# A two-layer graph network kernel: 64-row products on halves of TensorE, no placing transfers, new engine orders and a new beginning

## The chip, the cores and the metric

The kernel runs on one core of a Trainium2 chip. The metric is device time in microseconds (us) of one execution; the time of a kernel is the median over its runs. One further execution was taken by the hardware profiler, and all rows below are from that one.

## The reference, cut to what matters

There are 128 graphs of 64 nodes with 384 features, and a 0/1 adjacency matrix for each graph. Two layers follow each other, each ahead of it a layer norm and a ReLU, each added to its input.

```python
h = jnp.maximum(_layernorm(x, axis=-1), 0.0)
# layer 0, per graph
att = (h @ W1.T + b1) @ (h @ W2.T + b2).T / 28.0
fusion_att = softmax(where(adj == 0, NEG, softmax(where(adj == 0, NEG, att)) * prior))
no_self_att = softmax(where(adj == 1, NEG, att))
g_x1 = fusion_att @ h @ W3.T + b3
x = x + g_x1 + no_self_att @ g_x1 @ W4.T + b4
h = jnp.maximum(_layernorm(x, axis=-1), 0.0)
# layer 1, per graph
ctx = adj @ (h @ Wadj.T + badj) / deg + adj.T @ (h @ Wrev.T + brev) / rdeg + h @ Wself.T + bself
x = x + ctx + relation terms that depend on the degrees alone
```

Here `fusion_att` and `no_self_att` are called F and A. The kernel multiplies the small matrices first: it forms F h and (A F) h per graph, and then multiplies these by W3 and by the product W4 W3 (`W34T`). In layer 1 it forms adj h and adj.T h first (the neighbour sums), and then multiplies by Wadj and Wrev.

## The kernel before

**Tiles and turns.** A tile is 128 rows, that is two graphs of 64 nodes; a turn takes four tiles, and there are 16 turns. Two turns lie in the body of a hardware loop, so the orders written out by hand are those of one turn `t`, with parts of turn `n = t+1` and `m = t+2` in it. All engines run their own list in order and meet at semaphores. Float32 precision is kept by splitting operands into two float16 parts, high and low: `hn`, `h2n` (natural layout, rows on partitions), `hTp`, `h2Tp` (transposed by DMA), `yz_hi`/`yz_lo` (products), `fa_hi`/`fa_lo` (F and A F, times 1024). A product of split operands is three matmuls (`three`).

**TensorE (PE), order of a turn.** `yz_job` (the F products, lhsT is h, the moving operand is F or A F); `t_job` of the next turn, chunk 0 (scores' left operand, weights `G`); `x1_job` of the four tiles (18 matmuls each, `W3T` and `W34T`); `t_job` chunks 1 and 2; `agg_job` for tiles 0 and 1 (neighbour sums, layer 1); `drow_job` and `att_job` of the next turn (degrees, scores); `adj_job(0)`, `rev_job(0)`; `agg_job` for tiles 2 and 3; then self, adj and rev products of the other tiles, and among them `fT_job` and `af_job` of the next turn (transposes of F and A, and the product A F). `att_job` is 24 float32 matmuls; those of graph 0 write 64 columns to partitions 0 to 63, those of graph 1 to 64 to 127, in turn, so they stand on halves of TensorE's columns; the trace shows two records for each.

**Placing.** TensorE takes a contraction of 128 rows in `yz_job` and `agg_job`, although a graph has 64: for graph g the tile `h_parts[:, .., g]` holds the high half of h on the 64 partitions of that graph and the low half on the other 64, and F or the adjacency stands on all 128 partitions twice, so that one matmul adds the high and the low part. `h_parts` and `h2_parts` are filled by DMAs (`place_half`, `place`) issued by SyncE (SP): 4 per turn for `h_parts`, 8 for `h2_parts`. PE waits for `h_placed` ahead of the F products and for `h2_placed` ahead of the neighbour sums.

**The other engines.** ScalarE (ACT) makes the high parts and the norms, VectorE (DVE) the low parts, the statistics, the softmax and the residual sums, GpSimd (POOL) `rstd` (a power), the low part of h (`low_h`), `hT` (`join_hT`, high plus low) and `x + bias` (`add_bias`). After each `x1_job` DVE runs `residual0(t, i)`: sum, statistics, `ve`; POOL makes `rstd`, DVE `nmr` (`norm1_shift`), ACT two passes `norm1` (high part, and full), DVE `split_h2`.

**The beginning.** Before turn 0 the weights' products G = W1'W2 and W34 are formed in float32, and each group of weights gets a power-of-two scale from its largest entry: DVE's `absmax`, a transpose and a spreading matmul on PE (`transpose_largest`, `spread_largest`), then a short chain on DVE (`largest`, `at_least_tiny`, `powers`). All of it, the three layer-1 weights too, stands ahead of the first turn in DVE's and ACT's lists.

## Time and profile before

| | |
|---|---|
| median of 3 runs (lowest to highest) | 814.9 us (814.69 to 815.11) |
| time of the profiled execution | 815.7 us, of which the span of instructions is 813.7 us |
| instructions in the span | 15860 |
| PE busy, matmuls | 740.2 us, 91% |
| PE weight loads (PEld) | 467.9 us, 58% |
| DVE busy | 662.4 us, 81% |
| ACT busy | 359.1 us, 44% |
| POOL busy | 264.9 us, 33% |
| DMA queue, share of 16 engines | 47.0% |

A matmul's row starts when it starts and ends with its modelled end, so a row's duration holds the way through the array too and successive rows overlap; the cost of one matmul in a stream is the distance of two starts. "Idle before" is the time that an engine stood still ahead of an instruction, with the releaser that ended it.

### The profile page before, as it was taken

What the parts mean: (1) busy time and instruction counts of PE and PEld (TensorE: products, weight loads), DVE (VectorE), ACT (ScalarE), POOL (GpSimd) and SP (SyncE); (2) the same over time, 40 slices, a digit from 0 to 9 for tenths busy, and PEclk for the clock granted to TensorE, in tenths of its full rate; (3) what the DMA queues carried; (4) which work ended last, traced back from release to release, by engine and by line L of the source; (5) the groups of instructions that cost most, each with busy time, mean ns of one, the idle gap of its engine ahead of it and who ended that gap; (6) DMA issues with size and microseconds to landing.
All of it is one profiled execution on the core that took longest, in us unless ns stands there. A gap on an engine that the chain in (4) does not pass through costs nothing.

```text
span 813.7 us, 15860 instructions
## 1 busy us (share of the span) xinstructions
PE 740.2 (91%) x5669; PEld 467.9 (58%) x5669; DVE 662.4 (81%) x1498; ACT 359.1 (44%) x590; POOL 264.9 (33%) x273
## 2 busy tenths in 40 slices
PE   6849898989989898998989899998989999898978
PEld 4434565656556565655656565665656566565645
DVE  5688978888797888889797888979788897977754
ACT  4353536343453635345363534436363443635230
POOL 1332515143351505225160523525051342504010
PEclk8959999999999999999999999999999999999989
DMA  9524463635445373544537354443735354443131
GB/s 335 136 52 114 91 173 78 163 84 133 109 95 157 77 181 74 125 119 90 145 77 192 76 121 114 98 134 77 193 77 130 102 112 121 86 107 78 41 77 40
DMA packets 157083, 93.29 MB, mean 115 GB/s; under 512 B 102208, under 2 KB 151680, under 8 KB 157056
## 3 DMA queue, kind: packets, MB, share of 16 engines
q1 hardware_dynamic: 157056, 92.93, 47.0%
q8 instruction: 17, 0.28, 0.1%
q14 instruction: 10, 0.08, 0.0%
HBM read 30.77 MB, written 12.58 MB: 53 GB/s over the span
## 4 chain that ended last, share of the span: by engine, by line
issue 57%; POOL 25%; PE 10%; DVE 5%; ACT 1%; DMA 1%; POOLq 0%; SPq 0%; DVEq 0%
POOL x L473 9%; PE bank L1048 7%; POOL hn L465 6%; POOL hT L484 5%; POOL rstd L455 5%; PE bank L1121 1%; PE bank L1240 1%; DVE x L744 1%; DVE yz_lo L857 1%; DVE st L747 1%; DVE st L689 0%; DVE nmr L757 0%; DMA x<-in_w 0%; ACT hn L540 0%; ACT yz_hi L625 0%
## 5 line engine op out<-in xcount | busy, mean ns | idle before, releaser
L455 POOL TENSOR_TENSOR rstd<-ve,minus_half 128x1 f32<-128x1 f32 (+1 forms) x80 | 66.7, 834 | 472.9 <-DVE ve L752 417.5
L569 ACT ACTIVATE h2n<-x,nmr,rstd 128x384 f16<-128x384 f32 x64 | 45.2, 707 | 175.9 <-DVE nmr L757 175.9
L1121 PE MATMUL bank<-WselfT_hi,h2Tp 128*128 128x384 f16 x384 | 101.9, 327 | 0.0
L1048 PE MATMUL bank<-hTp,G_hi 128*128 128x512 f16 x288 | 87.7, 387 | 1.9 <-DMA hTp<-hn 1.9
L473 POOL TENSOR_TENSOR x<-xin,bias 128x384 f32<-128x384 f32 x64 | 82.9, 1323 | 5.4 <-DVE bias L1007 5.4
L1048 PE MATMUL bank<-WadjT_hi,yz_hi 128*128 128x384 f16 x192 | 63.3, 330 | 19.3 <-DVE yz_lo L857 19.3
L757 DVE SCALAR_TENSOR_TENSOR nmr<-mv,rstd 128x1 f32<-128x1 f32 x64 | 53.4, 835 | 29.1 <-POOL rstd L455 29.1
L465 POOL TENSOR_TENSOR hn<-h,hn 128x384 f16<-128x384 f32 x64 | 59.1, 955 | 41.4 <-ACT hn L540 41.4
L857 DVE SCALAR_TENSOR_TENSOR yz_lo<-bank,yz_hi 128x512 f16<-128x512 f32 x96 | 60.3, 684 | 14.8 <-ACT yz_hi L625 14.8
L849 DVE SCALAR_TENSOR_TENSOR yz_lo<-bank,yz_hi 128x512 f16<-128x512 f32 x96 | 58.9, 683 | 9.6 <-ACT yz_hi L609 9.6
L1048 PE MATMUL bank<-WadjT_hi,yz_lo 128*128 128x384 f16 x192 | 63.2, 329 | 0.0
L1048 PE MATMUL bank<-WadjT_lo,yz_hi 128*128 128x384 f16 x192 | 63.2, 329 | 0.0
L1048 PE MATMUL bank<-W3T_hi,yz_hi 128*128 128x384 f16 x192 | 62.6, 326 | 0.4 <-DVE yz_lo L849 0.4
L1048 PE MATMUL bank<-WrevT_hi,yz_hi 128*128 128x384 f16 x192 | 62.8, 327 | 0.0
L1048 PE MATMUL bank<-WrevT_lo,yz_hi 128*128 128x384 f16 x192 | 62.8, 327 | 0.0
L1048 PE MATMUL bank<-WrevT_hi,yz_lo 128*128 128x384 f16 x192 | 62.7, 326 | 0.0
L1048 PE MATMUL bank<-W3T_lo,yz_hi 128*128 128x384 f16 x192 | 62.6, 326 | 0.0
L1048 PE MATMUL bank<-W3T_hi,yz_lo 128*128 128x384 f16 x192 | 62.6, 326 | 0.0
L1048 PE MATMUL bank<-W34T_hi,yz_hi 128*128 128x384 f16 x192 | 62.6, 326 | 0.0
L1048 PE MATMUL bank<-W34T_lo,yz_hi 128*128 128x384 f16 x192 | 62.6, 326 | 0.0
L1048 PE MATMUL bank<-W34T_hi,yz_lo 128*128 128x384 f16 x192 | 62.6, 326 | 0.0
L1121 PE MATMUL bank<-WselfT_lo,h2Tp 128*128 128x384 f16 x192 | 62.6, 326 | 0.0
(164 smaller groups left out, 1731.7 us busy)
## 6 DMA issues: line engine op xcount, KB each, us to landing
xin<-in_x SPq DMA_DIRECT2D x16, 768.0 KB, 4.6
h_parts<-hn SPq DMA_DIRECT2D x64, 192.0 KB, 3.5
h_parts<-h2n SPq DMA_DIRECT2D x128, 96.0 KB, 2.3
out<-x SPq DMA_DIRECT2D x64, 192.0 KB, 2.6
adj_l<-in_adj_lay SPq DMA_DIRECT2D x32, 256.0 KB, 3.9
adj_n<-in_adj_nat SPq DMA_DIRECT2D x16, 256.0 KB, 3.9
w1s<-in_w SPq DMA_DIRECT2D x3, 576.0 KB, 12.8
x<-in_w SPq DMA_DIRECT2D x3, 384.0 KB, 5.4
```

The lines of the kernel that those rows point to most:

```text
L455: nc.gpsimd.tensor_tensor(rstd[:, ln, part], ve[:, ln, part], minus_half[:, part], ALU.pow).then_inc(signal, 1)
L465: nc.gpsimd.tensor_tensor(hn[:, i, 1], h[:, i], hn[:, i, 0], ALU.subtract).then_inc(g_h_lo, 1)
L473: nc.gpsimd.tensor_tensor(x1[:, t.par, i], xin[:, t.par, i], bias0[:], ALU.add).then_inc(g_xb, 1)
L484: nc.gpsimd.tensor_tensor(hT[:, c].rearrange("p (t w) -> p t w", t=TILES), hTp[:, :, 0, c], hTp[:, :, 1, c], ALU.add).then_inc(g_hT, 1)
L569: nc.scalar.activation(h2n[:, i, 0], x1[:, t.par, i], ACT.Relu, bias=nmr[:, 1, i:i + 1], scale=rstd[:, 1, i:i + 1]).then_inc(s_h2_hi, 1)
L744: nc.vector.scalar_tensor_tensor(out=x1[:, t.par, i], in0=ps(J_X1[i], D), scalar=down[:, 1:2], in1=x1[:, t.par, i], op0=ALU.mult, op1=ALU. ...
L747: nc.vector.bn_stats(st6[:, 1, i], x1[:, t.par, i]).then_inc(v_st, 1)
L757: nc.vector.scalar_tensor_tensor(out=nmr[:, 1, i:i + 1], in0=mv[:, 1, i, 0:1], scalar=-1.0, in1=rstd[:, 1, i:i + 1], op0=ALU.mult, op1=ALU ...
L849: nc.vector.scalar_tensor_tensor(out=yz_lo[:, k % C, part], in0=bank[(J_YZ + k) % 8][:].rearrange("p (t i) -> p t i", t=2), scalar=1.0 / F ...
L857: nc.vector.scalar_tensor_tensor(out=yz_lo[:, k % C, part], in0=bank[J_AGG[k] % 8][:].rearrange("p (t i) -> p t i", t=2), scalar=AGG_SCALE ...
L1048: last = nc.tensor.matmul(to, lhsT, rhs, start=(k == 0), stop=(k == len(products) - 1))
L1121: last = nc.tensor.matmul(ps(J_SELF[i], D), lhsT, rhs, start=False, stop=(k == len(g) - 1))
```

## The change

It does these things:

- `h_parts`, `h2_parts` and all placing DMAs go (12 per turn on SP). `yz_job` and `agg_job` contract the 64 rows of one graph, taken from `hn` and `h2n` as they are; graph 0 lies on partitions 0 to 63, graph 1 on 64 to 127, so the two graphs' matmuls stand on different halves of TensorE's rows, alternate in the list, and write to different banks. Low and high parts are now matmuls of their own: 72 for the F products of a turn instead of 48, 48 for the neighbour sums instead of 24. `hn` has two buffers, and a buffer `h0` is split off `h`.
- Banks are given by hand (`B_...`) instead of job numbers.
- PE's order: `t_job` chunks 0 and 1 behind the F products, chunk 2 behind the first neighbour sums; `adj_job(1)` waits for the second neighbour sums' low parts (`v_agg_lo` 8).
- DVE: the first four `split_agg` ahead of `split_h2(3)` and of `norm0_stats(m)`; `weights(n)` ahead of `result_self(0)`; the second `split_fa` ahead of `result_adj(3)`. ACT: `copy_agg` of the first half ahead of `norm1(3)`, `exp_scores` ahead of `norm0`. POOL: `add_bias` and `join_hT` at the head of the turn, ahead of the `rstd` of the residuals.
- SP: loads of the adjacency stand between the transposes, in halves.
- The beginning: x is loaded first; ten matmuls of `ones` stand ahead of G; first masks go to ACT; statistics and norm of the second turn come earlier; the bias sums are folded into matmuls; the scales of the layer-1 weights, their splits and `rows` move into turn 0.

```diff
-                if not is_last(t, 2):
+                more2 = not is_last(t, 2)
+                if more2:
...
-                    sp.wait_ge(s_adjb, t.plus(1).count(1, 1))
-                    load_lay(t.plus(2))
-                    sp.wait_ge(v_adj, t.count(5, 5))
-                    load_adj(t.plus(2))
-                for pair in range(2):
-                    sp.wait_ge(v_h2_lo, t.count(4, 2 * pair + 2))
-                    tiles = slice(2 * pair, 2 * pair + 2)
-                    place(h2_parts, h2n, tiles, h2_placed[pair])
-                    transpose(h2Tp, h2n, tiles, h2T_in[pair])
-                if not is_last(t, 2):
-                    send_h(t.plus(2))
+                sp.wait_ge(v_h2_lo, t.count(4, 2))
+                if more2:
+                    load_lay(t.plus(2), 0)
+                transpose(h2Tp, h2n, slice(0, 2), h2T_in[0])
+                if more2:
...
+                sp.wait_ge(v_h2_lo, t.count(4, 4))
+                if more2:
+                    load_adj(t.plus(2), 0)
+                transpose(h2Tp, h2n, slice(2, 4), h2T_in[1])
+                if more2:
+                    low_ready(sp, t.plus(2))
+                    load_adj(t.plus(2), 1)
+                    transpose(hTp, hn[:, t.par], slice(0, TILES), hT_in)
                 for i in range(TILES):
                     wait(sp, v_out, t.count(4, i + 1))
                     sp.dma_start(out_v[t.index][:, i], x1[:, t.par, i]).then_inc(out_sent[t.par], 16)
...
+                if isinstance(t.it, int) and t.index == 0:
+                    pool.wait_ge(s_bias, 1)
+                x1_free(t)
+                for i in range(TILES):
+                    add_bias(t, i)
+                if more:
+                    hT_arrived(t.plus(1))
+                    for c in range(C):
+                        join_hT(c)
                 for i in range(TILES):
                     rstd_of(t, (v_ve, t.count(4, i + 1)), g_rstd, 1, slice(i, i + 1))
-                    if more and i < C:
-                        if i == 0:
-                            hT_arrived(t.plus(1))
-                        join_hT(i)
...
+                def copy_agg(half, q):
+                    act.wait_ge(agg_full, t.count(8, 4 * half + q + 1))
+                    nc.scalar.activation(agg_part(agg_hi, half, q), agg_bank(q), ACT.Copy,
+                                         scale=AGG_SCALE).then_inc(s_agg_hi, 1)
+                for q in range(4):
+                    copy_agg(0, q)
+                if more:
+                    copy_tT(n, 2)
                 norm1(t, 3)
...
-                for k in range(C):
-                    copy_agg(k)
                 if more:
                     copy_drow(n)
                     copy_scores(n)
+                for q in range(4):
+                    copy_agg(1, q)
+                if more:
+                    exp_scores(n)
                 if more2:
-                    norm0(t.plus(2))
-                for k in range(C, 2 * C):
-                    copy_agg(k)
+                    norm0(t.plus(2), 0)
+                    norm0(t.plus(2), 1)
+                if more:
+                    exp_fusion(n)
                 if more2:
-                    high_h(t.plus(2))
-                if more:
-                    exp_scores(n)
-                if more:
-                    exp_fusion(n)
+                    high_h(t.plus(2), 0)
+                    high_h(t.plus(2), 1)
+                if more:
                     copy_fT(n)
...
+                start = isinstance(t.it, int) and t.index == 0
...
+                    if start and k == 1:
+                        scales_w1()
+                if start:
+                    low_weight("W3T", W3s, 1, (s_W3_hi, 1), v_W3_lo)
...
+                if start:
+                    down_scales()
+                    mean_scales(t)
+                    low_weight("WadjT", w1s[:, 0], 2, (s_W1_hi, 1), v_W1_lo)
...
+                if start:
+                    low_weight("WrevT", w1s[:, 1], 3, (s_W1_hi, 2), v_W1_lo)
...
                 norm1_shift(t, 3)
+                for q in range(4):
+                    split_agg(t, 0, q)
+                split_h2(t, 3)
+                if start:
+                    rank_rows()
+                    low_weight("WselfT", w1s[:, 2], 4, (s_W1_hi, 3), v_W1_lo)
                 if more2:
                     norm0_stats(m)
-                split_h2(t, 3)
-                for k in range(C):
-                    split_agg(t, k)
+                if more:
+                    shift_scores(n)
                 if more2:
                     norm0_shift(m)
-                if more:
-                    shift_scores(n)
-                for k in range(C, 2 * C):
-                    split_agg(t, k)
+                for q in range(4):
+                    split_agg(t, 1, q)
                 if more:
                     edge_rows(n)
                     mean_scales(n)
+                    weights(n)
...
-            def yz_job(t, k):
...
-                    for g in range(2):
-                        parts = h_parts[:, t.par, i, g, chunk(c)]
-                        last = group(to[:, :, graph(g)], [(parts, hi[:, :, graph(g)]), (parts, lo[:, :, graph(g)])])
-                last.then_inc(yz_full, 1)
-            def agg_job(t, k):
...
-                    for g in range(2):
-                        last = group(to[:, :, graph(g)], [(h2_parts[:, i, g, chunk(c)], adjs[:, :, graph(g)])])
-                last.then_inc(agg_full, 1)
...
+            def yz_job(t, c):
+                def fa(part, i, g):
+                    return part[graph(g), i].rearrange("p (m t) -> p m t", m=2)[:, :, graph(g)]
+                for i in range(TILES):
+                    for step in range(3):
+                        for g in range(2):
+                            lhsT = hn[graph(g), t.par, i, step // 2, chunk(c)]
+                            last = nc.tensor.matmul(yz_bank(2 * c + g)[:, 2 * i:2 * i + 2], lhsT,
+                                                    fa((fa_hi, fa_lo, fa_hi)[step], i, g), start=(step == 0),
+                                                    stop=(step == 2))
+                            if i == TILES - 1 and step == 2:
+                                last.then_inc(yz_full, 1)
+            def agg_job(t, half):
+                for c in range(C):
+                    for k in range(2):
+                        i = 2 * half + k
+                        for part in range(2):
+                            for g in range(2):
+                                adjs = adj_b[graph(g), t.par, i].rearrange("p (m t) -> p m t", m=2)[:, :, graph(g)]
+                                to = 4 * c + 2 * k if c < 2 else 2 * k
+                                last = nc.tensor.matmul(agg_bank(g if c < 2 else 2 + g)[:, to:to + 2], h2n[graph(g), i, part, chunk(c)], adjs,
+                                                        start=(part == 0), stop=(part == 1))
+                                if c > 0 and k == 1 and part == 1:
+                                    last.then_inc(agg_full, 1)
...
             def turn(t):
...
                 pe.wait_ge(v_fT_lo, t.count(1, 1))
                 pe.wait_ge(v_af_lo, t.count(1, 1))
-                pe.wait_ge(h_placed[t.par], t.dma(4, 4))
...
+                low_ready(pe, t)
+                if start:
+                    pe.wait_ge(s_bias, 1)
+                yz_job(t, 0)
+                if start:
+                    spread_largest(2)
+                yz_job(t, 1)
+                yz_job(t, 2)
+                if more:
...
                     t_job(n, 0)
-                pe.wait_ge(v_yz_lo, t.count(6, 3))
-                x1_job(t, 0)
-                x1_job(t, 1)
+                    t_job(n, 1)
                 pe.wait_ge(v_yz_lo, t.count(6, 6))
-                x1_job(t, 2)
-                x1_job(t, 3)
-                if more:
-                    t_job(n, 1)
+                if start:
+                    pe.wait_ge(v_W3_lo, 1)
+                for i in range(TILES):
+                    x1_job(t, i)
...
+                pe.wait_ge(v_h2_lo, t.count(4, 2))
...
+                agg_job(t, 0)
+                if more:
                     t_job(n, 2)
-                pe.wait_ge(s_adjb, t.count(1, 1))
-                pe.wait_ge(h2_placed[0], t.count(64, 64))
-                if more:
-                    pe.wait_ge(s_tT, n.count(3, 2))
-                for k in range(C):
-                    agg_job(t, k)
...
                     drow_job(n)
                     att_job(n)
...
+                if start:
                     pe.wait_ge(v_W1_lo, 3)
                     pe.wait_ge(v_rank, 2)
-                pe.wait_ge(v_agg_lo, t.count(6, 3))
+                pe.wait_ge(v_agg_lo, t.count(8, 4))
                 adj_job(0)
                 rev_job(0)
-                pe.wait_ge(h2_placed[1], t.count(64, 64))
...
+                pe.wait_ge(v_h2_lo, t.count(4, 4))
+                agg_job(t, 1)
+                pe.wait_ge(s_drow, t.count(1, 1))
...
                 rank_job(t, 0)
                 rank_job(t, 1)
                 self_job(t, 0)
                 self_job(t, 1)
+                pe.wait_ge(v_agg_lo, t.count(8, 8))
                 adj_job(1)
-                pe.wait_ge(v_agg_lo, t.count(6, 6))
...
+            for k in range(10):
+                nc.tensor.matmul(bank[7][:, 0:P], ones[:], ones[:], start=True, stop=True)
...
```

The beginning, in the same diff's order of DVE: `norm0_stats(Turn(0, 1))` and `absmax` of W3 and W4 come ahead of `degrees`; `low_weight("W3T", ..)`, the bias sums and the work on `rows` leave the list between `weights(first)` and turn 0, and the two `split_fa` stand on either side of the three `absmax` of the layer-1 weights. On ACT `exp_scores(first)` stands straight behind `copy_scores(first)`, and `high_weight("W3T", ..)` behind `exp_fusion(first)`; the high parts of the layer-1 weights stand in turn 0 ahead of `norm1(t, 0)`. On PE `att_job(first)` stands ahead of `W34_job`, and `transpose_largest(2, 6)` behind `af_job(first)`.

## Rows read from the trace of the kernel before

**Rows 1.** Waits of PE; columns: total us, times, longest us.

```profile
PE bank L1048 <- DVE yz_lo L857: 19.3, 16, 1.8
PE bank L1048 <- DMA h_parts<-h2n: 15.0, 16, 3.7
PE bank L1087 <- ACT tT L550: 12.8, 15, 1.7
```

**Rows 2.** Timeline, first F product of turns 0, 1, 15; columns: start, us, instruction, idle.

```profile
56.79 0.26 PE L1048 MATMUL bank<-fa_hi,h_parts 128*128 128x128 f16 x1 [1.61 <-DVE fa_lo L816]
...
108.87 0.22 PE L1048 MATMUL bank<-fa_hi,h_parts 128*128 128x128 f16 x1
...
767.74 0.22 PE L1048 MATMUL bank<-fa_hi,h_parts 128*128 128x128 f16 x1
```

**Rows 3.** Timeline of PE, middle of a turn that starts at 391.06, and its `af_job`.

```profile
411.05 0.38 PE L1048 MATMUL bank<-hTp,G_lo 128*128 128x512 f16 x1
412.34 0.84 PE L1048 MATMUL bank<-adj_b,h_parts 128*128 128x128 f16 x12 [0.91 <-DMA h_parts<-h2n]
413.01 0.59 PE L1048 MATMUL bank<-adj_b,sel 128*128 128x512 f16 x2
414.39 1.62 PE L1087 MATMUL bank<-hT,tT 128*64 128x64 f32 x48 [0.78 <-ACT tT L550]
417.13 0.34 PE L1048 MATMUL bank<-WadjT_hi,yz_hi 128*128 128x384 f16 x1 [1.12 <-DVE yz_lo L857]
...
435.57 1.05 PE L1048 MATMUL bank<-AT,Fn 128*128 128x128 f32 x8
436.46 0.33 PE L1048 MATMUL bank<-WrevT_hi,yz_hi 128*128 128x384 f16 x1
```

**Rows 4.** Timeline of DVE and POOL, residual chain of tiles 0 and 3, same turn.

```profile
398.81 0.62 DVE L744 SCALAR_TENSOR_TENSOR x<-bank,down,x 128x384 f32<-128x384 f32 x1 [1.27 <-PE bank L1048]
...
401.09 1.10 DVE L757 SCALAR_TENSOR_TENSOR nmr<-mv,rstd 128x1 f32<-128x1 f32 x1 [0.66 <-POOL rstd L455]
...
412.17 0.16 DVE L757 SCALAR_TENSOR_TENSOR nmr<-mv,rstd 128x1 f32<-128x1 f32 x1 [0.44 <-POOL rstd L455]
...
401.02 1.15 POOL L484 TENSOR_TENSOR hT<-hTp 128x512 f32<-128x512 f16 x1
```

**Rows 5.** Timeline of ACT, same turn: norm of a tile, scores' operand, neighbour sums.

```profile
409.46 0.71 ACT L569 ACTIVATE h2n<-x,nmr,rstd 128x384 f16<-128x384 f32 x1 [2.25 <-DVE nmr L757]
...
413.58 0.76 ACT L550 ACTIVATE tT<-bank,tb,pow 128x512 f32<-128x512 f32 x1
414.24 1.55 ACT L625 ACTIVATE yz_hi<-bank 128x512 f16<-128x512 f32 x3
```

**Rows 6.** Timeline of PE in the beginning, around the first `att_job`.

```profile
26.85 2.10 PE L1048 MATMUL bank<-h2n,h_parts 128*128 128x384 f32 x6
28.88 1.62 PE L1087 MATMUL bank<-hT,tT 128*64 128x64 f32 x48
...
30.60 4.04 PE L1048 MATMUL bank<-h2n,h_parts 128*128 128x384 f32 x12
```

**Rows 7.** Timeline of ACT and DVE in the beginning, and at turn 0's start.

```profile
36.97 0.61 ACT L582 ACTIVATE e<-a 128x512 f32<-128x512 f32 x1
...
33.49 0.69 DVE L776 TENSOR_TENSOR a<-a,amax 128x512 f32<-128x512 f32 x1
...
43.77 0.76 DVE L810 TENSOR_TENSOR Fn<-zm,frec 128x256 f32<-128x256 f32 x2
...
46.56 3.86 DVE L916 TENSOR_REDUCE mx<-w1s 128x1 f32<-128x1152 f32 x3
...
58.32 1.41 DVE L946 SCALAR_TENSOR_TENSOR WadjT_lo<-w1s,up,WadjT_hi 128x1152 f16<-128x1152 f32 x1
```

**Rows 8.** Timeline of DVE, second half of the same turn.

```profile
412.25 1.93 DVE L689 BATCH_NORM_STATS2 st<-xin 128x6 f32<-128x384 f32 x4
...
415.19 1.88 DVE L857 SCALAR_TENSOR_TENSOR yz_lo<-bank,yz_hi 128x512 f16<-128x512 f32 x3
...
417.06 0.68 DVE L768 TENSOR_TENSOR a<-sc,mask 128x512 f32<-128x512 f32 x1
417.78 1.37 DVE L772 TENSOR_TENSOR a<-a,neg 128x512 f32<-128x512 f32 x1
```

More of the change, by code:

```diff
@@ L505, in _ @@
             norm0(Turn(0, 0))
-            low_h(Turn(0, 0))
+            rest_of_constants()
             hT_arrived(Turn(0, 0))
@@ L510, in _ @@
             norm0(Turn(0, 1))
-            pool.wait_ge(v_bias, 2)
-            x1_free(Turn(0, 0))
-            for i in range(TILES):
-                add_bias(Turn(0, 0), i)
-            low_h(Turn(0, 1))
+            low_h(Turn(0, 0))
             turns(pool, turn, turn)
@@ L657, in _ @@
+            first = Turn(0, 0)
+            act.wait_ge(consts_ready, 2)
+            nc.scalar.activation(table[:], minus_half[:, 0:1], ACT.Copy)
+            first_masks()
+            norm0(first, 0)
+            norm0(first, 1)
             act.wait_ge(v_scale[0], 4)
@@ L915, in absmax, with low_second @@
+            def low_second(pair):
+                dve.wait_ge(s_h_hi, 2 + pair + 1)
+                for i in range(2 * pair, 2 * pair + 2):
+                    nc.vector.tensor_tensor(hn[:, 1, i, 1], h[:, i], hn[:, 1, i, 0], ALU.subtract).then_inc(v_h1_lo, 1)
             def absmax(out, weight, axis, signal):
@@ L966, in _ @@
             nc.vector.tensor_scalar(row_scale[:], row_neg[:], -2.0, 1.0, ALU.mult, ALU.add).then_inc(v_cols, 1)
+            norm0_stats(first)
+            dve.wait_ge(w12_in[0], 16)
+            absmax(mx12[:, :, 0], w12s[:, 0], AX.X, v_absmax)
+            norm0_shift(first)
+            for c in range(1, C):
+                dve.wait_ge(w12_in[c], 16)
+                absmax(mx12[:, :, c], w12s[:, c], AX.X, v_absmax)
+            dve.wait_ge(v_absmax, C)
+            dve.wait_ge(mx_zeros, 1)
+            nc.vector.tensor_reduce(mx[:, 0, 0:2], mx12[:], AX.X, ALU.max).then_inc(v_mx, 1)
             largest(0)
@@ L1109, in x1_job @@
                 g = [three(yz_hi[:, c, i, part], yz_lo[:, c, i, part], w_hi[w][:, c], w_lo[w][:, c])
-                     for w, part in (("W3T", y), ("W34T", zz)) for c in range(C)]
-                group(ps(J_X1[i], D), sum(g, [])).then_inc(x1_full, 1)
+                     for w, part in (("W34T", zz), ("W3T", y)) for c in range(C)]
+                group(ps(B_X1[i], D), sum(g, [])).then_inc(x1_full, 1)
             def rank_job(t, i):
-                nc.tensor.matmul(ps(J_SELF[i], D), drow[:, t.par, chunk(i)], rank[:], start=True, stop=False)
+                nc.tensor.matmul(ps(B_SELF[i], D), drow[:, t.par, chunk(i)], rank[:], start=True, stop=False)
             def self_job(t, i):
@@ L1120, in self_job @@
                 for k, (lhsT, rhs) in enumerate(g):
-                    last = nc.tensor.matmul(ps(J_SELF[i], D), lhsT, rhs, start=False, stop=(k == len(g) - 1))
+                    last = nc.tensor.matmul(ps(B_SELF[i], D), lhsT, rhs, start=False, stop=(k == len(g) - 1))
                 last.then_inc(out_full, 1)
             def neighbours_job(i, job, part, w):
-                g = [three(yz_hi[:, c, i, part], yz_lo[:, c, i, part], w_hi[w][:, c], w_lo[w][:, c]) for c in range(C)]
+                hi, lo = agg_hi[:, i // 2, :, i % 2, part], agg_lo[:, i // 2, :, i % 2, part]
@@ L1309 @@
     half = half + [zero_row] * (LO - len(half))
+    padded_columns = np.zeros((P, 2, 64), np.float32)
+    for k, e in enumerate((REL, REL_REV)):
+        for part in (0, LO):
+            padded_columns[:, k, part + k] = v[b + "E"][e]
     sent = {
```

656 lines of the change are left out of this document (319 added, 337 removed).

## The prediction, made before the changed kernel ran

> **What bounds the kernel now.** The page's shares (the table above) put PE first, DVE second. I read the waits of PE next, then one turn of PE, DVE, POOL and ACT, then the beginning. The starts of the F products cut the span into a beginning of 56.79 us, turn 0 of 52.08 (to 108.87), fourteen turns of (767.74 - 108.87) / 14 = 47.06, and a last turn with its stores of 813.7 - 767.74 = 45.96 [rows 2]. In a middle turn PE is never out of work for long: it stands still at three places, each time for data that another engine makes from PE's own last product [rows 1, 3]. From the end of a 512-column matmul's stream (411.05 + 0.22) to the neighbour sums at 412.34 it is 1.07 us (placing DMAs); from the degrees' two matmuls (to 413.45) to the scores at 414.39 it is 0.94 (ACT's copy `tT`); from the scores' end (about 415.84) to 417.13 it is 1.29 (low parts of the neighbour sums). With some 0.3 us ahead of the F products (for `fa_lo`) that is 3.6 us of 47.1: PE works 43.5 us in a turn. So a turn falls if PE's list gets shorter, if the three waits are filled, and not otherwise. The beginning is another matter: there DVE's list sets the end. The exponents of the scores start on ACT 2.8 us after their operand was ready (33.49 + 0.69 to 36.97), Fn is only formed at 43.77, and the three `absmax` of the layer-1 weights take 3.86 us ahead of turn 0 [rows 7].
>
> **PE's list.** One neighbour-sum matmul of 128 columns costs 0.67 / 12 = 0.056 us (412.34 to 413.01) [rows 3]; the 48 F products have the same shape, 2.7 us a turn. The change makes 72 and 48 such matmuls. Whether two on different row halves overlap is not shown by the trace; the nearest row is the scores, on column halves. A float32 record of 128 columns costs 0.89 / 8 = 0.111 us (435.57 to 436.46), one of 64 columns would cost 0.055, and 48 would take 2.66 us; they take 1.62 less some 0.2 for the last one's way through, 1.42 [rows 3]. Halves there overlap nearly fully, a pair per 0.059. Bounds: all overlapped, 36 pairs x 0.058 = 2.1 us for the F products (-0.6) and 24 x 0.058 = 1.4 for the sums (+0.05); none overlapped, 72 x 0.056 = 4.0 (+1.3) and 2.7 (+1.35). I take the first, since each pair also has its own banks. The low part of h against `fa_lo`, which the 128-row form had for nothing, is left out: three steps, not four.
>
> What does a change between whole array and halves cost? In the beginning six float32 records of 384 columns drawn 2.10 us are followed by the scores 2.03 us after their start, where twelve are drawn 4.04, so six cost 1.94 in a stream: the switch costs 0.09 us [rows 6]. Six switches a turn are new at the F products and the two sums: 0.5 us. The Trainium skill ("TensorEngine Tiling (Array Packing)", section Tiling Modes) says that changing the mode, unlike changing only the tile, drains TensorE; it gives no price. By that rule the switch is the way through the array of the last matmul, which this row would put near 0.1; how it stands with row halves no run shows yet, and a larger one is the third rival below. PE's list: 43.5 - 0.6 + 0.05 + 0.5 = 43.5. The list as such gains nothing.
>
> **The waits.** Let T = 0 be the first F product of a turn. F products and switches to 2.3, two chunks of `t_job` (9 x 0.216 each) to 6.2. Meanwhile ACT's and DVE's six copies and splits go as before (DVE 0.61 each), the last at 5.4: the x1 products start at 6.2 unhindered and end at 9.1, 12.1, 15.0, 17.9.
>
> The residual chain: from L744 to the start of `nmr` 2.28 us, and `nmr` 1.10 [rows 4]. It ends with POOL's `join_hT` (401.02 + 1.15), while the fourth, with no join beside it, takes 0.16: the join, not the work, holds it. The change puts joins and `add_bias` ahead of the products, so a tile's chain falls from 3.4 to 2.5 us, less than the 2.93 a tile's products take, and DVE no longer falls behind. `h2`'s low part of tile 1 is then ready at 17.4, ahead of 17.9: the first wait (1.07) goes, and with the placing DMAs off the path nothing takes its place. The transposes for the self products go from SP at 17.4 and are needed at 27. If the joins were late, the old 0.94 a tile would come back and the sums would wait some 1 us.
>
> Sums to 18.8, `t_job` chunk 2 to 20.8, degrees to 21.2. ACT's list there: tile 2's two norm passes end at 19.3 (0.7 each), four copies of sums (1.55 us for the same elements, some 1.65 in four), `tT` 0.76 [rows 5]: ready at 21.75. So 0.55 us of the second wait stays. Scores to 23.3. DVE's first splits end at 22.9: the third wait (1.29) goes. `adj` and `rev` of tile 0 to 26.3, second sums, rank and self products to 30.6.
>
> Here is a new wait, `v_agg_lo` 8 ahead of `adj_job(1)`. DVE's list ahead of it, from the last x1 product at 17.95: residual and `nmr` of tile 3 to 20.95, four splits to 22.9 (1.88 for three of 512 columns [rows 8]), `split_h2(3)` to 23.7 (it waits for ACT's norm of tile 3, now behind four copies and `tT`), statistics of turn m 2.55 to 26.2, four passes of `shift_scores` at 0.72 to 29.1 (the second took 1.37 beside POOL's `add_bias`, which is not there any more [rows 8]), four splits to 31.1. PE waits 0.5 us. After it PE has 14.1 us of work to the end of the turn; DVE's softmax, results and splits keep ahead by some tenths (Fn at 38.3 against 38.8 needed, results of tile 2 at 41.5 against 42.3). The last `fa_lo` is 0.7 us ahead of the next F products, since it now stands ahead of two results: the 0.3 goes.
>
> A turn: 43.5 + 0.55 + 0.5, and 0.65 that I keep for the tight places behind `adj_job(1)`, 45.2 us; 14 x (47.06 - 45.2) = 26 us gained. Bounds: no wait but the two 44.2; all of POOL's `low_h` and `add_bias` now falling on DVE's softmax (two or three passes at +0.7, as in rows 8) 46.5.
>
> **Beginning, turn 0, end.** The scores' matmuls stand ahead of the W34 products (2.03 us [rows 6]) and so come at 26.3; shifted by 32.1; exponents at 32.2 instead of 36.97. DVE's list from there to Fn loses statistics of turn 1 (2.5, moved ahead to where DVE idled), the W3 split (1.4) and a bias sum (0.55): Fn at 36.7 instead of 43.77. Then DVE has the W34 splits 1.6, two `fa` splits 1.4, `absmax` 3.86 [rows 7]: first F product at 44.2, -12.6 us (the wait of `af_job` for the third largest-entry chain is gone too). Bounds -8 (weights or x landing late) and -15. Turn 0 pays some of it back: the W3 split and three splits of 1.41 us [rows 7], the scale chain and the rank rows put about 8 us into DVE's list ahead of `adj_job(1)`, where there is no slack; before, turn 0 was 5.0 us above a middle one. 45.2 + 8 + 1.3 for a slow clock at its start, 54.5: +2.4 (bounds 0 and +5). In the last turn there is nothing to fill waits with: before, they were up to 3.7 us for the placed sums and 1.8 for the low parts (the longest of rows 1); now 2.9 ahead of x1 (splits at 5.2) and 2.8 ahead of the sums' use, with fewer further on: -2.7.
>
> Sum: 813.7 - 12.6 + 2.4 - 26 - 2.7 = 774.8 of span; 2.0 us lie around the span in the profiled execution (815.7), which is 0.8 above the median: 776.
>
> **Rivals.**
> A, slower: the two row halves don't overlap. Then a turn's 60 pairs cost 0.112 instead of 0.058, +3.2 us; some 0.5 hides in the wait at `adj_job(1)`: 14 x 2.7 + 6 for turn 0 and the last = 44, 820 us. It decides from 39 us lost, 2.4 a turn, that is pairs at 0.098 us. For it: no row shows row halves, and each half loads its own 128-column weights for each 128 columns that pass. Against it: the scores' 64-column weights kept pace at 0.03 a record. The Trainium skill ("TensorE: Matmul & The Clock Gate", Part 3) says that a matmul with few rows takes as long as a whole one and that the gain is concurrency alone, which is this rival's price; "TensorEngine Tiling (Array Packing)", Restrictions and Gotchas, adds that different row tiles cannot use one PSUM bank at once, which the separate banks heed. By that rule the overlap holds. Chance 0.09.
> B, DVE becomes the bound: from the last x1 product to the last result DVE has 28 us of work with hardly a gap. With POOL's work beside the softmax a turn is 46.5: 776 + 14 x 1.3 = 794. Chance 0.13.
> C, each switch drains a whole matmul's way, drawn 0.84 - 11 x 0.056 = 0.22 us [rows 3], not 0.09: +0.8 a turn, 776 + 12 = 788. Chance 0.08.
> The forecast itself, 776 within 760 and 790 by its own bounds, 0.70.
>
> **The numbers.** 0.2% (1.6 us) is about what a measurement of this kernel can tell from no change. The range 760 to 800 takes in B and C, and leaves out A and a beginning that gains nothing. Faster: all but A, and a little of it, 0.90; within 0.2% 0.02; slower 0.08.
>
> **What would show it.** F products: starts 2.1 us from first to last, pairs 0.06 apart (A: 4.0). `nmr` 0.16 at all four tiles. PE's wait for placing gone; a wait of about 0.5 for `tT` and of 0.5 for the sums' low parts ahead of `adj_job(1)` in each turn; none ahead of the x1 products. First F product at 44, second turn's at 99. It is wrong if turns stay at 47, if DVE's list behind x1 ends later than reckoned, or if turn 0 gives back more than 5 us.

## The result, and the profile after

The changed kernel takes 783.0 us (median of 4 runs, 782.64 to 783.75) against 815.0 us before it (median of 4, one run more than in the table above, 814.69 to 816.35): ratio 0.9606, interval 0.9589 to 0.9622. Forecast were 776 us, range 760 to 800. The profiled execution took 782.64 us, its span 780.8 us.

Span and busy times from the page after:

```profile
span 780.8 us, 17479 instructions
...
PE 741.1 (95%) x6461; PEld 455.3 (58%) x6461; DVE 621.2 (80%) x1524; ACT 365.1 (47%) x645; POOL 254.5 (33%) x269
```

The waits of PE (total us, times, longest us), which answer to [rows 1]:

```profile
PE bank L1143 <- ACT tT L577: 8.4, 16, 1.9
PE bank L1150 <- DVE Fn L858: 6.7, 7, 1.0
PE bank L1104 <- DVE yz_lo L902: 5.1, 7, 3.9
PE bank L1104 <- DVE WselfT_lo L943: 3.9, 1, 3.9
...
PE bank L1104 <- DVE yz_lo L896: 3.1, 1, 3.1
```

PE is busy for as long as before (741.1 and 740.2 us) in a span that is 32.9 us shorter: work was not taken from it, waits were. The wait for placing is gone, those for the sums' low parts (`yz_lo` L902, 19.3 before) and for `tT` are small. New is one for Fn: 1.03 us in six of the middle turns, and 0.49 us once in the beginning. The `yz_lo` L902 of 3.9 us and the 3.1 us (`yz_lo` L896) are of the last turn, `WselfT_lo` of turn 0.

The span by its parts, from the view of stretches of time (us from and to, length, busy time and number of each engine, PEclk the granted clock): turn 0, the fourteen middle turns, the last turn.

```profile
44.12:99.38 55.26, 50.91 (x407) 30.88 (x407) 44.70 (x107) 26.08 (x43) 14.74 (x16) 0.91 0.28 65
99.38:733.34 633.96, 618.82 (x5559) 379.89 (x5559) 517.53 (x1277) 303.80 (x540) 218.58 (x218) 1.00 0.34 84
733.34:780.80 47.46, 37.55 (x305) 22.32 (x304) 23.91 (x55) 11.41 (x22) 2.98 (x4) 0.93 0.15 38
```

The starts are those of the first F products, as in [rows 2]. Set against the terms of the prediction (us):

| part | before | forecast | after | after less forecast |
|---|---|---|---|---|
| beginning | 56.79 | 44.2 | 44.12 | -0.1 |
| turn 0 | 52.08 | 54.5 | 55.26 | +0.8 |
| 14 middle turns, each | 47.06 | 45.2 | 45.28 | +1.2 in all |
| last turn with stores | 45.96 | 43.3 | 47.46 | +4.2 |

(633.96 / 14 = 45.28.) The four add up to the 6 us by which the span was missed; most of it is the last turn, which became longer, not shorter. The view of stretches of the last turn, before and after: the products adj and rev of tile 0 behind the last wait (18 matmuls).

```profile
789.74:794.42 4.68, 4.68 (x18) 2.39 (x19) 0.00 (x0) 0.00 (x0) 0.00 (x0) 0.61 0.68 139
```

```profile
756.80:761.42 4.62, 4.62 (x18) 2.22 (x18) 0.41 (x1) 0.00 (x0) 0.00 (x0) 0.65 0.55 89
```

They ran at the same low granted clock before the change too, so that loss was already in the 45.96 us.

PE in the middle of a turn that starts at 371.69, with the lines of [rows 3], and DVE's `nmr` of its first and fourth tile, with [rows 4]:

```profile
389.50 0.84 PE L1215 MATMUL bank<-adj_b,h2n 64*128 64x128 f16 x24
...
393.26 1.62 PE L1143 MATMUL bank<-hT,tT 128*64 128x64 f32 x48 [0.44 <-ACT tT L577]
394.81 0.34 PE L1104 MATMUL bank<-WadjT_hi,yz_hi 128*128 128x384 f16 x1
...
383.11 0.16 DVE L805 SCALAR_TENSOR_TENSOR nmr<-mv,rstd 128x1 f32<-128x1 f32 x1 [0.66 <-POOL rstd L487]
...
392.17 0.16 DVE L805 SCALAR_TENSOR_TENSOR nmr<-mv,rstd 128x1 f32<-128x1 f32 x1 [0.44 <-POOL rstd L487]
```

No wait stands ahead of the sums any more, 24 of them take 0.78 us (389.50 to the next start at 390.28), and `nmr` is short at the first tile too.

The middle turns alternate: 44.86 us (371.69 to 416.55), then 45.92 (416.55 to 462.47); seven are short and six long, and the last of them takes 44.46. DVE, POOL and PE around An and Fn: the first two rows are of the beginning, where POOL is idle, the next two of a short turn, the rest of a long one.

```profile
34.71 0.84 DVE L843 TENSOR_TENSOR An<-e,rsum 64x256 f32<-64x256 f32 x2
...
36.71 0.76 DVE L858 TENSOR_TENSOR Fn<-zm,frec 128x256 f32<-128x256 f32 x2
...
405.30 1.46 DVE L843 TENSOR_TENSOR An<-e,rsum 64x256 f32<-64x256 f32 x2
...
405.39 4.33 POOL L498 TENSOR_TENSOR hn<-h,hn 128x384 f16<-128x384 f32 x4 [6.39 <-ACT hn L567]
...
450.35 4.08 POOL L498 TENSOR_TENSOR hn<-h,hn 128x384 f16<-128x384 f32 x4 [6.39 <-ACT hn L567]
...
450.38 2.22 DVE L843 TENSOR_TENSOR An<-e,rsum 64x256 f32<-64x256 f32 x2
...
454.36 1.56 DVE L858 TENSOR_TENSOR Fn<-zm,frec 128x256 f32<-128x256 f32 x2
...
455.97 0.55 PE L1150 MATMUL bank<-id,Fn 128*128 128x128 f32 x3 [1.03 <-DVE Fn L858]
```

POOL's `low_h` starts 0.09 us behind An in the short turn and 0.03 us ahead of it in the long one. In the one An's first half is free (0.41 and 1.04 us, 1.46 for the pair), in the other both halves wait for POOL (1.16 and 1.04, 2.22 for the pair), and PE is the one that pays: 1.03 us for Fn.

### The profile page after: what moved, and what is told of

Read it like the earlier page. It is cut to its first block, busy times and chain, and to the rows that moved or that the text cites. A ratio compares the mean times of both kernels' runs of the same rounds, so it can differ in the third digit from the quotient of the medians.

```text
span 780.8 us, 17479 instructions
## 1 busy us (share of the span) xinstructions
PE 741.1 (95%) x6461; PEld 455.3 (58%) x6461; DVE 621.2 (80%) x1524; ACT 365.1 (47%) x645; POOL 254.5 (33%) x269
## 4 chain that ended last, share of the span: by engine, by line
PE 60%; DVE 27%; issue 8%; ACT 3%; POOL 1%; DMA 1%; DVEq 1%; POOLq 0%; ACTq 0%
PE bank L1104 46%; PE bank L1177 5%; PE bank L1200 4%; DVE st L737 4%; DVE yz_lo L902 3%; DVE Fn L858 2%; DVE An L843 2%; PE bank L1215 2%; DVE a L820 1%; DVE amax L822 1%; PE bank L1150 1%; DVE a L816 1%; ACT h2n L604 1%; DVE x L891 1%; DVE esum L830 1%
## 5 line engine op out<-in xcount | busy, mean ns | idle before, releaser
L487 POOL TENSOR_TENSOR rstd<-ve,minus_half 128x1 f32<-128x1 f32 (+1 forms) x80 | 69.3, 866 | 356.0 <-DVE ve L800 271.2
L498 POOL TENSOR_TENSOR hn<-h,hn 128x384 f16<-128x384 f32 x60 | 62.7, 1073 | 90.3 <-ACT hn L567 90.3
L792 DVE SCALAR_TENSOR_TENSOR x<-bank,down,x 128x384 f32<-128x384 f32 x64 | 39.3, 614 | 52.1 <-PE bank L1104 52.0
L669 ACT ACTIVATE yz_hi<-bank 128x256 f16<-128x256 f32 (+1 forms) x128 | 51.9, 488 | 58.5 <-PE bank L1215 58.5
L650 ACT ACTIVATE yz_hi<-bank 128x512 f16<-128x512 f32 x96 | 48.9, 614 | 51.9 <-PE bank L1200 51.9
L507 POOL TENSOR_TENSOR x<-xin,bias 128x384 f32<-128x384 f32 x64 | 66.2, 1064 | 12.1 <-ACT bias L726 12.1
L896 DVE SCALAR_TENSOR_TENSOR yz_lo<-bank,yz_hi 128x512 f16<-128x512 f32 x96 | 59.0, 681 | 13.0 <-ACT yz_hi L650 13.0
L902 DVE SCALAR_TENSOR_TENSOR yz_lo<-bank,yz_hi 128x256 f16<-128x256 f32 (+1 forms) x128 | 62.2, 547 | 6.6 <-ACT yz_hi L669 6.6
L518 POOL TENSOR_TENSOR hT<-hTp 128x512 f32<-128x512 f16 x48 | 54.0, 1154 | 40.9 <-DMA hTp<-hn 33.6
```

The lines of the kernel that those rows point to most:

```text
L487: nc.gpsimd.tensor_tensor(rstd[:, ln, part], ve[:, ln, part], minus_half[:, part], ALU.pow).then_inc(signal, 1)
L498: nc.gpsimd.tensor_tensor(hn[:, t.par, i, 1], h0[:, i], hn[:, t.par, i, 0], ALU.subtract).then_inc(g_h_lo, 1)
L507: nc.gpsimd.tensor_tensor(x1[:, t.par, i], xin[:, t.par, i], bias0[:], ALU.add).then_inc(g_xb, 1)
L518: nc.gpsimd.tensor_tensor(hT[:, c].rearrange("p (t w) -> p t w", t=TILES), hTp[:, :, 0, c], hTp[:, :, 1, c], ALU.add).then_inc(g_hT, 1)
L650: nc.scalar.activation(yz_part(yz_hi, k), yz_bank(k), ACT.Copy, scale=1.0 / F_SCALE).then_inc(s_yz_hi, 1)
L669: nc.scalar.activation(agg_part(agg_hi, half, q), agg_bank(q), ACT.Copy, scale=AGG_SCALE).then_inc(s_agg_hi, 1)
```

## The experiments

Ratios are to the kernel before, which was run again beside each set and had medians of 815.8 to 816.2 us there; differences of about 1 us between runs of different sets say nothing.

**1. Which part brought the turns down: the joins alone, in the kernel before.**

```diff
             def turn(t):
...
+                if more:
+                    hT_arrived(t.plus(1))
+                    for c in range(C):
+                        join_hT(c)
                 for i in range(TILES):
                     rstd_of(t, (v_ve, t.count(4, i + 1)), g_rstd, 1, slice(i, i + 1))
-                    if more and i < C:
-                        if i == 0:
-                            hT_arrived(t.plus(1))
-                        join_hT(i)
```

> The kernel before the change, and in it one thing alone: POOL's three join_hT stand ahead of the rstd of the four tiles. 128-row products, placing transfers, PE's order and the beginning stay. Theory A (what the middle turns gained came from the joins): nmr takes 0.16 us, split_h2 of tile 1 starts some 1.1 us earlier, the placing transfers of the first sums land in time, the waits ahead of the sums (1.07), of the scores (0.94) and of adj_job(0) (1.29) shrink by 1.0 to 2.2 us in sum: 15 turns, 782 to 800 us. Theory B (the placing transfers hold the sums, the joins do not matter without the 64-row products): 811 us or more.

Measured: 788.95 us, ratio 0.9657 (0.9613 to 0.9701). Theory A. The stretches (turn 0, middle turns), and the timeline of DVE and PE in a middle turn:

```profile
57.73:106.11 48.38, 45.60 (x349) 29.56 (x350) 42.07 (x96) 24.23 (x39) 20.07 (x19) 0.97 0.61 138
106.11:739.58 633.47, 616.10 (x4888) 393.10 (x4888) 518.14 (x1249) 302.56 (x499) 223.73 (x216) 1.00 0.49 117
```

```profile
387.93 0.16 DVE L757 SCALAR_TENSOR_TENSOR nmr<-mv,rstd 128x1 f32<-128x1 f32 x1 [0.66 <-POOL rstd L455]
...
398.11 0.83 PE L1048 MATMUL bank<-adj_b,h_parts 128*128 128x128 f16 x12
...
399.30 1.62 PE L1087 MATMUL bank<-hT,tT 128*64 128x64 f32 x48
401.94 0.34 PE L1048 MATMUL bank<-WadjT_hi,yz_hi 128*128 128x384 f16 x1 [1.02 <-DVE yz_lo L857]
```

`nmr` is short. With all placing DMAs still there, the placing wait of [rows 3] is gone, the wait for `tT` too, and a middle turn takes 633.47 / 14 = 45.25 us: as little as after the whole change. The order of four lines on POOL made the middle turns shorter. The 64-row products, the banks and PE's new order together added nothing to that: they removed the last 1.02 us ahead of `adj_job(0)` and paid as much elsewhere, 0.44 us for `tT` and, in every second turn, 1.03 at Fn.

**2. The joins back between the `rstd`, in the kernel after.** The reverse edit of POOL's list.

> POOL's three join_hT stand between its rstd of the tiles again, as before the change, instead of ahead of them; add_bias stays where the change put it. Theory (the residual chain is short because no join runs beside nmr): nmr of tiles 0 to 2 takes 1.1 us again instead of 0.16, DVE falls behind by some 0.9 us a tile, and the neighbour sums wait 1 to 2 us for the low part of h2 in each turn: 14 to 28 us more, 797 to 811 us. Rival (the chain is hidden behind the 11.8 us of x1 products anyway): nmr is longer, but no wait of PE grows, 783 us.

Measured: 808.24 us, ratio 0.991 (0.9895 to 0.9925). The price is as the theory said, its place is another. The timeline of DVE, PE and ACT in a middle turn, then PE's largest wait (8.4 us in the changed kernel):

```profile
394.65 1.10 DVE L805 SCALAR_TENSOR_TENSOR nmr<-mv,rstd 128x1 f32<-128x1 f32 x1 [0.66 <-POOL rstd L487]
...
401.47 0.85 PE L1215 MATMUL bank<-adj_b,h2n 64*128 64x128 f16 x24 [0.36 <-DVE h2n L811]
...
406.46 0.74 PE L1143 MATMUL bank<-hT,tT 128*64 128x64 f32 x18 [1.66 <-ACT tT L577]
...
404.13 1.60 ACT L669 ACTIVATE yz_hi<-bank 128x512 f16<-128x512 f32 x4
405.61 0.79 ACT L577 ACTIVATE tT<-bank,tb,pow 128x512 f32<-128x512 f32 x1
```

```profile
PE bank L1143 <- ACT tT L577: 25.3, 16, 1.7
```

`nmr` is 1.10 us again. The sums wait 0.36 us for the low part; the larger part shows two engines further on: ACT's norm of the third tile is late (its `nmr` takes 1.10 us too), so its copies of the sums are (404.13), `tT` behind them (405.61), and the scores wait 1.66 us. Rival: refuted.

**3. An ahead of POOL's `low_h`.**

```diff
                     weights(n)
+                    off_edge_weights(n)
                 result_self(t, 0)
                 result_adj(t, 0)
-                if more:
-                    off_edge_weights(n)
                 result_rev(t, 0)
```

> DVE's two off_edge_weights instructions (An) stand straight behind weights(n), ahead of result_self(0), instead of behind result_adj(0). Theory (An takes 1.46 and 2.22 us instead of 0.84 because POOL's low_h runs beside it, and that makes PE wait 1.03 us for Fn in every second middle turn): An runs ahead of low_h in 0.84 us, the wait of 1.03 goes in seven turns, all middle turns take 44.9 us: 776 us (774 to 778). Rival (Fn, the next such instruction, meets low_h or add_bias just as late): the wait stays and the time is 783 us.

Measured: 774.17 us, ratio 0.9484 (0.9471 to 0.9497). DVE and POOL in a turn that was one of the long ones:

```profile
444.73 0.85 DVE L843 TENSOR_TENSOR An<-e,rsum 64x256 f32<-64x256 f32 x2
...
448.84 1.48 DVE L858 TENSOR_TENSOR Fn<-zm,frec 128x256 f32<-128x256 f32 x2
...
446.07 3.97 POOL L498 TENSOR_TENSOR hn<-h,hn 128x384 f16<-128x384 f32 x4 [6.40 <-ACT hn L567]
```

An takes 0.85 us; Fn meets POOL as before, but early enough, and PE's 1.03 us wait is gone from every middle turn (six had it, not the seven of the expectation). The long turns fall to 44.66 us, the short ones to 44.55. The gain is 9 us, not the 7 reckoned: the short turns' 0.3 us (a wait of 0.09 for Fn, and PE's new start behind it) went too.

**4. Do the halves overlap, and for how far?** Two orders of the same products; first within each chunk all matmuls of graph 0 ahead of graph 1's, for the F products and the sums:

```diff
-                for i in range(TILES):
-                    for step in range(3):
-                        for g in range(2):
+                for g in range(2):
+                    for i in range(TILES):
+                        for step in range(3):
```

> The products are the same, only their order differs: within a chunk all matmuls of graph 0 stand ahead of those of graph 1, for the F products and for the neighbour sums, so that no two halves of the rows alternate any more. Theory (two halves overlap because neighbours in the list stand on different halves): each matmul then takes the 0.056 us that a 128-column one takes alone; 72 F products go from 2.12 to some 4.0 us, 24 sums from 0.78 to some 1.4. A turn is longer by about 2.0 + 1.2, 16 turns by about 45 to 50 us: 825 to 835 us, slower than before the change. Rival (a 64-row matmul is short in itself, whatever stands beside it): starts stay 0.028 us apart and the time stays at 783.

Then, since 800.21 us (ratio 0.981, 0.9795 to 0.9825) lay between the two, all 36 F products of graph 0 ahead of all 36 of graph 1:

> The 72 F products of a turn stand with all 36 of graph 0 ahead of all 36 of graph 1 (the copies and splits follow that order; the sums are left as they are). In the kernel with chunks of 12 and 12 the 72 took 3.10 us instead of 2.12, where 4.03 had been expected; the second half's first matmul started beside the ninth of the first half. Theory (PE starts a matmul of the other half as long as it stands only some four places behind in the list): one change of half is left with an overlap, 72 x 0.056 - 0.2 = 3.8 us, 1.7 us more a turn, about 810 us. Rival (a fixed share overlaps, whatever the runs' length): 3.1 us, 799 us.

Measured: 814.59 us, ratio 0.9984 (0.9972 to 0.9997). The views of stretches with the 72 F products of one turn: after, with runs of 12 and 12 (second row its 24 sums, in runs of 4 and 4), and with 36 and 36.

```profile
371.69:373.81 2.12, 2.12 (x73) 2.02 (x73) 1.23 (x3) 1.24 (x3) 1.65 (x2) 1.00 0.17 64
```

```profile
379.88:382.98 3.10, 3.10 (x74) 3.00 (x73) 2.21 (x4) 2.23 (x5) 1.81 (x2) 1.00 0.41 75
398.67:399.46 0.79, 0.79 (x26) 0.69 (x25) 0.76 (x5) 0.79 (x2) 0.00 (x0) 1.00 0.19 16
```

```profile
389.65:393.56 3.91, 3.91 (x73) 3.81 (x72) 3.02 (x5) 2.84 (x5) 1.84 (x2) 1.00 0.43 107
```

3.91 / 72 = 0.054 us each: a 64-row matmul alone takes as long as one of 128 rows (0.056 [rows 3]). The Trainium skill ("TensorE: Matmul & The Clock Gate", Why this matters for your kernels) says the same of 32 rows; the trace agrees for 64. The overlap of the F products alone is worth 31.6 us, the size of the whole gain, so rival A of the prediction was the right danger. Its price per pair was right: the F products take 1.79 us more and a middle turn 1.81 (46.67 for 44.86). None of it hid in a wait, though, as rival A had assumed for some 0.5 us, and turn 0 paid more than its share: 60.92 us for 55.26, at a granted clock of 0.85 where it was 0.91. But the overlap does not need neighbours in the list: the sums in runs of 4 lose 0.01 us, and F products in runs of 12 overlap in part. My figure for those runs (4.0 us) was wrong; the rival of fixed shares falls with the 36.

**5. PE kept busy in the last turn.**

```diff
+            def keep_busy(b, times):
+                for k in range(times):
+                    nc.tensor.matmul(ps(b, D), w_hi["G"][:, 0, chunk(0)], w_hi["G"][:, 0], start=True, stop=True)
...
                     t_job(n, 1)
+                else:
+                    wait(pe, v_out, t.count(4, 0))
+                    keep_busy(6, 18)
                 pe.wait_ge(v_yz_lo, t.count(6, 6))
...
                     att_job(n)
+                else:
+                    keep_busy(1, 22)
```

> In the last turn alone PE has 18 matmuls of 384 columns more ahead of its wait for the x1 products' low parts (2.9 us of the 3.1 that it waits) and 22 ahead of its wait ahead of adj_job(0) (3.6 of 3.9); nobody reads what they write. Theory (behind each of the two waits PE runs at half its clock for some 3.4 us, x1 of tile 0 takes 4.62 us instead of 2.93, adj and rev of tile 0 the same): the clock stays high, both take 2.93 us, the last turn falls from 47.5 to about 44.1 us, 779.6 us. Rival (the waits alone set the last turn, or the slow start has another cause): x1 of tile 0 stays at 4.62, 783 us.

Measured: 779.28 us, ratio 0.955 (0.9537 to 0.9563). The stretch of the x1 products of tile 0 (18 matmuls) after; then, with PE kept busy, that stretch and the one of adj and rev of tile 0 (4.62 us after, see the result):

```profile
738.58:743.20 4.62, 4.62 (x19) 2.32 (x20) 0.00 (x0) 0.00 (x0) 0.00 (x0) 0.63 0.00 0
```

```profile
739.46:742.40 2.94, 2.94 (x19) 1.78 (x19) 0.00 (x0) 0.00 (x0) 0.00 (x0) 1.00 0.00 0
...
756.00:759.03 3.03, 3.03 (x18) 1.68 (x18) 0.41 (x1) 0.00 (x0) 0.00 (x0) 1.00 0.50 96
```

Behind its waits of 3.06 and 3.88 us PE had a granted clock of 0.63 and 0.65 in the mean, part of the stretch at 1.2 GHz; with matmuls in the waits it has 2.4 GHz throughout, and the same products take 1.6 to 1.7 us less. The last turn ends 44.28 us behind its start instead of 47.46. The x1 products still start 5.24 us behind the turn's first F product and `adj_job(0)` 4.73 us behind the first sums, as without the extra matmuls, so it is the clock alone that was gained.

**6. The beginning: two W34 products ahead of the first scores again.** `W34_job(0)` and `W34_job(1)` stand ahead of `att_job(first)`, behind a wait for `s_tT` 2.

> In the beginning the first two W34 products stand ahead of the first scores again (they also wait for the tT copies that free their banks). Theory (DVE's softmax chain behind the scores sets the first F product): the scores start some 2.4 us later, 29.0 instead of 26.56; shift_scores had 0.7 us of slack behind other DVE work, so all behind it is 1.7 us later, the first F product at 45.9 instead of 44.12; 785 us. Rival (the largest entries and the weights set it): first F product at 44.1, 783 us.

Measured: 786.39 us, ratio 0.9631 (0.9611 to 0.9652). PE's scores and Fn transposes, and DVE's and POOL's work at Fn:

```profile
29.81 1.62 PE L1143 MATMUL bank<-hT,tT 128*64 128x64 f32 x48
...
41.27 0.93 PE L1150 MATMUL bank<-id,Fn 128*128 128x128 f32 x4 [4.57 <-DVE Fn L858]
...
39.56 1.56 DVE L858 TENSOR_TENSOR Fn<-zm,frec 128x256 f32<-128x256 f32 x2
...
39.69 2.29 POOL L507 TENSOR_TENSOR x<-xin,bias 128x384 f32<-128x384 f32 x2 [13.70 <-ACT bias L726]
```

The theory holds: the first F product comes at 48.03, 3.91 us later than in the profile after, and 2.5 us later than in the latest of the other profiles with that beginning (45.57, experiment 4). It had been put at 45.9; the scores started 0.8 us later than reckoned, and Fn, late, met POOL's first `add_bias` (1.56 us instead of 0.76). Turn 0 gave 1.3 us of it back (53.97 us).

**7. Turn 0: PE's wait for the layer-1 weights moved later**, from ahead of `adj_job(0)` to ahead of `rank_job(t, 0)` (for `adj_job(0)` two of the three low parts are awaited).

> In turn 0 PE no longer waits ahead of adj_job(0) for WselfT_lo and the rank rows, which it needs first at rank_job(0); that wait is moved there, past adj_job(0), rev_job(0) and the second neighbour sums. Theory (DVE's list sets turn 0): adj_job(0) starts some 3.3 us earlier, but PE then waits ahead of adj_job(1) for the second sums' low parts, whose splits stand behind the statistics and shift_scores on DVE and cannot start ahead of 81.8; they end at some 83.7, so turn 0 gains 1 to 1.7 us of the 3.9: 781.5 to 782. Rival (PE's wait sets it): the whole 3.9 us come out, 779 us.

Measured: 782.77 us, ratio 0.9592 (0.9575 to 0.961), which cannot be told from the changed kernel. The timeline of PE, and the stretch of `adj_job(1)`:

```profile
73.37 0.32 PE L1104 MATMUL bank<-WadjT_hi,yz_hi 128*128 128x384 f16 x1 [0.74 <-DVE yz_lo L902]
...
83.72 0.34 PE L1104 MATMUL bank<-WadjT_hi,yz_hi 128*128 128x384 f16 x1 [3.00 <-DVE yz_lo L902]
```

```profile
83.72:86.17 2.45, 2.45 (x9) 1.21 (x10) 2.27 (x7) 1.64 (x4) 0.00 (x0) 0.59 0.00 0
```

In the changed kernel `adj_job(0)` started so:

```profile
76.55 0.34 PE L1104 MATMUL bank<-WadjT_hi,yz_hi 128*128 128x384 f16 x1 [3.91 <-DVE WselfT_lo L943]
```

It now comes 3.2 us earlier, but PE then waits 3.00 us ahead of `adj_job(1)`, which starts at 83.72 instead of 85.43: DVE's list sets turn 0. The 1.7 us that were left went to the clock. Behind the wait it is 0.59, nine matmuls take 2.45 instead of 1.46 us, and the next rank product starts at 88.20, where it started at 88.22. This slow stretch is not a new one: it moved with the wait. In the changed kernel it stood behind the 3.91 us, where adj and rev of tile 0 took 4.71 us at a clock of 0.64; here they take 3.02 at 1.00.

**8. Experiments 3, 5 and 7 in one kernel, and then one more order:** chunk 2 of `t_job` ahead of the first sums, ACT's copy `tT` ahead of the copies of the sums, DVE's statistics ahead of `split_h2(3)`.

> An early, the busy last turn and the later wait of turn 0 in one kernel. If the three are independent, as they lie in different turns or lists: 783.0 - 8.9 (An early, measured) - 3.7 (last turn, measured) - 1 to 1.7 = 768.7 to 769.5 us. Rival (what one gives another takes back): above 771 us.

Measured: 769.63 us, ratio 0.9431 (0.9413 to 0.945), the fastest version: the single gains add up (783.03 - 8.86 - 3.75 - 0.26 = 770.2).

> The three edits together, and t_job chunk 2 of the next turn stands ahead of the first neighbour sums instead of behind them, ACT's copy tT ahead of the copies of the sums, and DVE's statistics of turn m ahead of split_h2(3) (turn 0 keeps the old place). Theory (PE's 0.44 us wait ahead of the scores is only ACT's copy right behind its product): the sums cover the copy, the wait goes; the sums' splits end 0.1 to 0.3 us later than PE wants them ahead of adj_job(0), so a turn gains 0.15 to 0.35 us: 2 to 5 us less than the kernel with the three edits. Rival (ACT and DVE have no slack behind the sums, the wait goes over to adj_job(0) or adj_job(1)): as fast as that kernel or up to 5 us slower.

Measured: 772.16 us, ratio 0.9457 (0.9438 to 0.9476): the rival. PE in a middle turn:

```profile
389.04 1.62 PE L1144 MATMUL bank<-hT,tT 128*64 128x64 f32 x48
391.14 0.34 PE L1105 MATMUL bank<-WadjT_hi,yz_hi 128*128 128x384 f16 x1 [0.48 <-DVE yz_lo L902]
```

The scores don't wait any more; `adj_job(0)` waits 0.48 us instead. The 0.44 us were not free to take: ACT's copies and DVE's splits of the sums had no slack behind them, and a middle turn became 0.2 us longer (44.75 for 44.54).

## Why the prediction was right, and where not

**The direction and the middle turns' 25 of the 32.9 us** rest on the step "the join, not the work, holds it", and experiments 1 and 2 show it from both sides: the joins alone give 27 us in the kernel before (816 to 789), and their return costs 25 in the kernel after. The step "the list as such gains nothing" is as right: PE's busy time did not fall. That the placing wait would go was right; it goes because `h2`'s low part is earlier, with the placing DMAs in place too.

**The overlap** (2.12 us forecast 2.1; 0.78 for half the sums, forecast 0.7) and the switch hold. In the profile after, the x1 products take 11.80 us to the start of the sums; in experiment 8, where `t_job` follows them in the same mode, 11.70: 0.1 us for a switch. Rival C falls; rival A, with its 44 us, is what the kernel escaped.

**The middle turns**: 45.28 for 45.2, but not by the forecast's two waits alone. `tT` 0.44 (0.55 forecast) is right; the wait ahead of `adj_job(1)` is 0.1 to 0.2, not 0.5; the 0.65 us "for the tight places" were in truth rival B in small: POOL's `low_h` on DVE's An and Fn, 1.03 us in every second turn (experiment 3). The 0.65 was a reserve with no row behind it, and that the mean comes to 0.1 us is partly luck: with An early the same turns take 44.6.

**The beginning**: 44.12 for 44.2, and experiment 6 shows that DVE's chain behind the scores set its end; Fn came at 36.71, 36.7 forecast. That it fits to 0.1 us is luck: in the profiles of experiments 2 to 5, 7 and 8, where nothing in the beginning was changed, it took 44.19 to 45.57 us. The terms between are not proved one by one. One is not in the sum at all: PE's granted clock over the beginning was 0.81 before and 0.99 after, and no run separates what that gave.

**Turn 0**: +3.2 us for +2.4. DVE's list was named as the cause, and experiment 7 bears it out.

**The last turn is the term that failed**: "2.9 ahead of x1 and 2.8 ahead of the sums' use, with fewer further on: -2.7". It became 1.5 us longer. The -2.7 does not follow from the figures beside it: 2.9 + 2.8 is as much as the 3.7 + 1.8 of before, and there were no waits further on that could become fewer. In the last turn before, PE waited three times:

```profile
PE bank L1048 <- DMA h_parts<-h2n: 3.7, 1, 3.7
PE bank L1048 <- DVE yz_lo L857: 1.8, 1, 1.8
PE bank L1048 <- DVE yz_lo L849: 0.4, 1, 0.4
```

After, it waits 3.06 and 3.88 us, 1.1 us more in sum. The first was forecast (2.9). The second was forecast as 2.8, although the prediction's own times for a middle turn, sums to 18.8 and first splits to 22.9, give 4.1. The clock adds to it, but not with both of its slow stretches. The one behind the second wait is as long as before (4.62 and 4.68 us), so only the one behind the first wait is new: 1.7 us (experiment 5). Against it stand the first sums, which before ran at a clock of 0.52 behind the placing wait and took 1.38 us, and now take 0.85. Up to the first sums the last turn is as long as before (18.73 and 18.81 us): the wait for placing went, and the wait ahead of x1 with its slow stretch took its place. From the sums to `adj_job(0)` it is 1.54 us longer (4.73 and 3.19), which is the whole loss.

Open remains how much of the 12.7 us of the beginning each of its edits brought, and whether 128-row products with the joins ahead and An early would equal the 64-row form: it was not tried.

## What to carry to other kernels

An instruction of 1.1 us where its work takes 0.16 is a lead: look at what runs beside it on another engine before cutting the work, since reordering four lines there brought 27 us, and the rewrite of the products made the middle turns no shorter on top of it. A turn's waits move along the engines' lists, so a price found at one wait may be paid at another, two engines further (experiments 2, 7 and 8). In the last turn of a pipeline, list the waits and slow stretches that the measured turn already holds, and price each new wait with the clock behind it.

## What the runs showed of the hardware

- Matmuls on different row halves overlap without being neighbours. Runs of 4 on a half lose 0.01 us in 0.78, runs of 12 take 3.10 us and runs of 36 take 3.91, where full overlap takes 2.12. In the trace the first matmul of the second run of 12 starts beside the ninth of the first.
- A DVE instruction with two operands in SBUF waits for a POOL instruction that runs: `nmr` 0.16 and 1.10 us, the pair of An 0.84 and up to 2.22. A reduction (`fsum`) takes 0.42 us either way. The Trainium skill says so ("SBUF — State Buffer", Who interferes with whom): with two SBUF inputs DVE and GpSimd contend, and a reduction never does; the trace agrees. It adds that who issues first decides, and 0.12 us in the start of `low_h` decided here between 1.46 and 2.22 us.
- PE ran at 2.4 GHz ahead of its waits of 3.0 to 3.9 us; in the 2.5 to 4.6 us behind them the granted clock was 0.59 to 0.65 in the mean, part of the time at 1.2 GHz. Over the middle turns, with waits of 0.4 to 1.0 us in them, it was 1.00.
